# ScalarE's gate exponential moves one expert tile later and behind the token copy; VectorE writes the weight columns after the slots

## What was changed

ScalarE's `route_gate(B - 1)` moves from the start of step 3 into step 4, behind `gelu(4)` and `copy_tokens(6)` and ahead of two of the token normalizations. VectorE's `route_weights(1)`, two small instructions, moves from the start of step 4 to step 5, right behind `route_slots(1)`.

```diff
@@ scalar: step(p)
                     gelu(p)
                 if p + 2 < G:
                     copy_tokens(p + 2)
+                if p == 4:
+                    route_gate(B - 1)
                 if 2 <= p < 6:
 
                     for i in range(2):
@@
             copy_tokens(0)
             copy_tokens(1)
             for p in range(STEPS):
-                if p == 3:
-                    route_gate(B - 1)
                 step(p)
@@ vector: within(p, place)
                     add_bias(1)
                     route_pick(b, 2)
                     route_pick(b, 3)
-                elif (p, place) == (4, 0):
-                    route_weights(b)
                 elif (p, place) == (4, 1):
                     copy_normed(b, 0)
                 elif (p, place) == (5, 0):
                     route_slots(b)
+                    route_weights(b)
                 elif (p, place) == (6, 0):
```

## The program it belongs to

```python
x = x + conv_ref(ln_c(x), conv_W, conv_b)          # logits, row/column logsumexp, plan @ v
t = to_tokens(x)
xf = ln_t(t)
gate_logits = xf @ Wg + bg
top_w, top_i = jax.lax.top_k(gate_logits, 2)
top_w = jax.nn.softmax(top_w, axis=-1)             # the gate weights of this change
w_dense = jnp.sum(jax.nn.one_hot(top_i, E) * top_w[..., None], axis=1)
for e in range(E):                                 # E = 8, D = 128, hidden 512
    h = jax.nn.gelu(xf @ W1[e] + b1[e], approximate=False)
    out = out + w_dense[:, e:e+1] * (h @ W2[e] + b2[e])
t = t + out
```

## Baseline

| | before |
|---|---|
| time, median of 3 runs | 219.49 us |
| profiled execution's own time | 219.49 us |
| its span | 217.6 us |
| TensorE busy | 204.1 us (94%) |
| VectorE busy | 133.5 us (61%) |
| ScalarE busy | 127.1 us (58%) |
| GpSimd busy | 83.9 us (39%) |
| chain that ended last: PE, DVE, issue, ACT | 78%, 13%, 5%, 2% |
| TensorE's granted clock by 40 slices | 9 (90% or more), but 6 and 7 in slices 23 and 24 (119.7 to 130.6 us) |

### Its profile

One profiled execution on the slowest core, in us unless ns is written; L12 is line 12 of the kernel. 1 busy time (PEld: TensorE's weight loads), 2 busy tenths in 40 slices (PEclk: granted clock), 3 DMA queues, 4 the chain that ended last, 5 costly groups with the idle time before them and its releaser, 6 DMA issues.

```text
span 217.6 us, 4574 instructions
## 1 busy us (share of the span) xinstructions
PE 204.1 (94%) x1340; PEld 168.2 (77%) x1340; DVE 133.5 (61%) x412; ACT 127.1 (58%) x352; POOL 83.9 (39%) x169
## 2 busy tenths in 40 slices
PE   8979997999999987899997799999999999999994
PEld 4428883646477766565597799999999999999894
DVE  0397969597578996967478364333333346566733
ACT  2753786946314675644644656666776666676550
POOL 8700000000003137772003347777777777554000
PEclk9999999999999999999999679999999999999999
DMA  5999999400000001112640011114652181112252
GB/s 148 273 189 151 236 347 386 145 0 0 3 0 0 0 17 49 49 61 59 137 111 14 27 35 52 52 52 118 155 145 89 48 243 51 41 36 89 90 164 96
DMA packets 26679, 21.54 MB, mean 99 GB/s; under 512 B 3840, under 2 KB 22528, under 8 KB 26656
## 3 DMA queue, kind: packets, MB, share of 16 engines
q1 hardware_dynamic: 23712, 16.30, 30.4%
q0 software_dynamic: 2368, 4.89, 6.7%
q10 hardware_dynamic: 576, 0.08, 0.2%
HBM read 11.21 MB, written 10.04 MB: 98 GB/s over the span
## 4 chain that ended last, share of the span: by engine, by line
PE 78%; DVE 13%; issue 5%; ACT 2%; DVEq 0%; POOL 0%; ACTq 0%; POOLq 0%
PE ps_s L702 19%; PE ps_s L693 18%; PE ps_o L548 12%; PE ps_s L504 5%; PE ps_s L530 5%; DVE s_rows L945 3%; PE ps_o L593 2%; PE ps_o L504 2%; PE ps_a L482 2%; PE ps_a L493 2%; PE ps_a L466 1%; PE ps_o L598 1%; DVE top_at L1060 1%; PE ps_a L583 1%; PE ps_a L682 1%
## 5 line engine op out<-in xcount | busy, mean ns | idle before, releaser
L867 ACT ACTIVATE plan<-ps_s,w_now 128x128 f32<-128x128 f32 x184 | 52.6, 370 | 33.4 <-PE ps_s L693 33.4
L442 POOL DMA_INDIRECT ys_scratch<-s_rows,qk_hi x42 | 40.8, 973 | 39.0 <-DVE s_rows L1201 31.6
L702 PE MATMUL ps_s<-w_sb,plan 128*128 x368 | 50.3, 281 | 0.2 <-ACT plan L867 0.2
L693 PE MATMUL ps_s<-xt_sb,w_now 128*128 128x128 f32 x368 | 50.0, 280 | 0.0
L702 PEld LDWEIGHTS ps_s<-w_sb,plan 128*128 128x128 f32 x368 | 46.1, 197 | 0.7 <-issue 0.4
L693 PEld LDWEIGHTS ps_s<-xt_sb,w_now 128*128 128x128 f32 x368 | 45.7, 195 | 0.6 <-DVE w_now L1124 0.2
L1201 DVE TENSOR_TENSOR s_rows<-ps_s,b_sb 128x128 f32<-128x128 f32 x46 | 13.4, 292 | 42.7 <-PE ps_s L702 42.2
L436 POOL DMA_INDIRECT xs_scratch<-seeds,slot_of x32 | 30.8, 964 | 19.2 <-issue 11.6
L548 PE MATMUL ps_o<-plan,vs_sb 128*128 128x512 f32 x64 | 30.5, 598 | 2.2 <-ACT plan L798 1.8
L775 ACT ACTIVATE plan<-s_rows,row_min 128x1024 f32<-128x1024 f32 x16 | 18.4, 1151 | 15.7 <-DVE s_rows L945 15.4
L798 ACT ACTIVATE plan<-negz,col_min 128x1024 f32<-128x1024 f32 x16 | 18.3, 1143 | 12.5 <-PE ps_o L548 8.2
(11 more groups left out here) (168 smaller groups left out, 261.6 us busy)
## 6 DMA issues: line engine op xcount, KB each, us to landing
w_sb<-w SPq DMA_DIRECT2D x2, 2048.0 KB, 16.7
qk_hi<-xs_scratch SPq DMA_DIRECT2D x23, 65.5 KB, 2.3
qk_hi<-xs_scratch SPq DMA_DIRECT2D x23, 64.5 KB, 2.1
x_sb<-x SPq DMA_DIRECT2D x4, 256.0 KB, 4.6
ys_scratch<-zeros SPq DMA_DIRECT2D x1, 1024.0 KB, 10.3
negz<-ys_scratch SPq DMA_DIRECT2D x4, 256.0 KB, 3.7
lse_bc<-ys_scratch SPq DMA_DIRECT2D x4, 256.0 KB, 4.1
xs_scratch<-negz SPq DMA_DIRECT2D x1, 786.0 KB, 16.5
```

Of the source, the lines that this page charges most:

```text
L442: pool.indirect_dma_start((ys0_dram, ys1_dram)[g // TB], bass.IndirectOffsetOnAxis(xs_sb[:, g % ROWS, C:C + 1].bitcast(I32), 0), ys_sb[:, ...
L693: mm = pe.matmul(ps_h[:, g % 2, tile(k)], w1_now[:, g % RING, tile(k)], xt_sb[:, g % 2, :], start=True, stop=True)
L702: mm = pe.matmul(ps_y[:, g % 2, :], act_g[:, g % 4, tile(k)], w2_sb[:, bass.ds(expert[g], 1), k, :].rearrange("p o c -> p (o c)"), start=( ...
L867: ins = act.activation(act_g[:, g % 4, tile(k)], ps_h[:, g % 2, tile(k)], ACT.Gelu, bias=w1_now[:, g % RING, H + k:H + k + 1])
```

## Forecast, written ahead of the run

TensorE was taken to set the pace in the expert loop; 2.34 us of idle time plus 3.4 us of clock, together some 5.7 us, all on the chain, gave 213.8 us, range 212.6 to 217.0.

## Measured

Change in run time: -3.0%.

The kernel after takes 213.52 us, median of 5 runs (213.42 to 213.81), against 219.49 us before (still the median with two further runs, now 219.30 to 222.45): a ratio of 0.9701 (95% interval 0.9641 to 0.9762), 5.97 us less. The profiled execution took 213.42 us, its span is 211.5 us. The traces of both kernels lie within 0.2 us of each other up to step 3, so that times on their scales can be compared directly.

What follows compares the result with a forecast made beforehand.

Steps and rivals of the forecast that it cites:

- The idle time goes.: Step 3: gelu(3) starts near 116.6 us, the token copy ends near 117.9, so TensorE's 2.34 us of idle time go.
- If TensorE stays busy, the clock holds, another 3.4 us.: Behind TensorE's idle time: 7.60 us at a granted clock of 0.55 become about 4.2 us at full clock, 3.4 us saved.
- No new wait for the ranks.: The ranks need VectorE's selection, done at about 119.2 us, when TensorE would still be in outputs(3).
- Slots 3.5 us and the scatter 3 us earlier, the weights 0.4 us of VectorE.: Slots some 3.5 us earlier, weights costing VectorE 0.4 us before the next weight copy, GpSimd's scatter about 3 us earlier.
- the tail follows: At the kernel's end, the tail was to follow TensorE; no size of its own given.
- A new wait near step 7: Strongest opposite case: TensorE waits for VectorE's later weight copy, clock falls again, 220.5 us; no chance of its own given.
- the clock falls all the same: Only the idle time is saved, about 217 us; called more likely than the new wait near step 7, no number given.

## Looking back

### Why the prediction was right

The time fell by 5.97 us, from 219.49 to 213.52 us; the forecast was 213.8 us. **The cause:** ScalarE runs its instructions in order, and the gate function (for this batch a tanh, not the exponential of the title), which had to wait for VectorE until 119.33 us, stood ahead of a gelu whose input, the product hidden(3), was ready at 116.44 us. Behind that gelu came a token copy that TensorE needs. The kernel before (start, duration, engine, line, operation, count):

```profile
115.38 1.06 PE L693 MATMUL ps_s<-xt_sb,w_now 128*128 128x128 f32 x8
...
119.45 1.13 ACT L867 ACTIVATE plan<-ps_s,w_now 128x128 f32<-128x128 f32 x4
...
120.45 0.29 ACT L860 ACTIVATE xt_sb<-ps_o 128x128 f32<-128x128 f32 x1
```

So TensorE stood idle for 2.34 us, and then ran the next piece of work (a transpose, one tile's second product, the small products that rank batch 1's tokens, and the next tile) at a mean granted clock of 0.55, in 7.64 us instead of the 4.01 us that it takes now. Moving the gate function one tile later removes both: 2.34 + 3.63 = 5.97 us. The two profiled executions differ by 6.07 us; that the sum meets the difference of the medians to the last digit is chance. The Trainium skill (PSUM — Partial Sum Buffer, "Engine vs sequencer instructions") has ScalarE's queue as strictly first in, first out; the trace of before agrees, with the ready gelu started at 119.45 us, behind the gate function at 119.33.

- **"The idle time goes."** Right. The gelu starts at 116.32 us (forecast 116.6), the copy ends at 117.63 (117.9), and TensorE goes from hidden(4) into the next transpose without a gap; it is busy for all of the 2.40 us in which it had worked for 0.06 us.
- **"If TensorE stays busy, the clock holds, another 3.4 us."** Right. The piece is 3.63 us shorter; 3.24 us of that are the clock. The other 0.39 us, a slower start of TensorE behind the gap, are not in the forecast's sum of 5.7 us; that the sum comes near all the same is in part luck, as the forecast put the clock 0.16 us too high. That it was the idle time, and not something else in that stretch, is shown by the kernel before with ten products that nothing reads put into TensorE's gap: ScalarE waited as long as ever, the clock stayed at 1.00, the piece took 4.40 us, and the kernel took 216.33 us beside 219.98 us for the kernel before on the same chip, 3.65 us less by the medians. In the kernel before the clock was at 0.50 from 121.3 us on, ahead of the ranks' small products at 122.69 us, so these did not bring it down. The Trainium skill (TensorE: Matmul & The Clock Gate, "What's actually happening") has two levels for the clock, 1.2 and 2.4 GHz; the trace agrees, with a granted clock of 0.50 in the low stretch and 1.00 on either side of it.
- **"No new wait for the ranks."** Right: VectorE's selection of the experts is done at 119.04 us, and the ranks start at 119.14 us, behind outputs(3), without idle time of TensorE.
- **"Slots 3.5 us and the scatter 3 us earlier, the weights 0.4 us of VectorE."** Sizes off, with no effect. The slots end 4.06 us earlier; the two weight instructions lie between 122.75 and 123.31 us, 0.56 us with the gap between them; GpSimd's scatter starts at 123.59 us instead of 127.66, 4.07 us earlier. The next weight copy ends at 123.75 us, ahead of hidden(7) at 124.13 us. GpSimd starts its last result scatter at 194.70 us instead of 200.79 us: the tail follows.
- **"A new wait near step 7" and "the clock falls all the same"**, the ways to 220.5 and to 217 us, did not come: TensorE is busy for all of the 31.5 us from 118.5 to 150.0 us, and the granted clock is 9 tenths or more in all 40 slices.

What the forecast did not part is which half of the change does it. On a chip where the kernel before took 219.98 us, ScalarE's move alone, with VectorE's weight columns back at their old place, gave 213.86 us, and the columns waited for nothing, since the gate function ends at 119.97 us there and VectorE comes to them at 120.20 us. Beside ScalarE's move, VectorE's part is neutral. Of ScalarE's move, most is the way out from ahead of the gelu: behind the copy but still in step 3 the kernel took 214.94 us, 5.04 us less than before. There TensorE still waits 0.83 us for the token normalizations behind the gate function. One tile later that wait is gone too, and the exact place in step 4 matters little: at its start, ahead of the next gelu, the kernel took 214.07 us.

### What to carry to other kernels

Look for an instruction that waits on an engine with slack while later instructions of the same engine, already ready, are needed by the pacing engine; the sign in a trace is an idle bracket on both engines at one place, and the cure is to move that instruction behind the work that is ready, as late as its own reader allows. Price the pacing engine's idle time with the stretch behind it, since a fallen clock cost more here (3.24 us) than the idle time (2.34 us). Where the wait can't be moved, filling TensorE's gap with products that nothing reads still gave back 3.65 us by the medians.

### What the runs showed of the hardware

The clock fell after idle time of 2.34 us on TensorE, and not at once: the granted clock was still 1.00 up to 121.29 us, 0.4 us into the next work. It was then 0.50 until 128.0 us, though TensorE was busy throughout, and 1.00 again from 128.2 us: the lower and the upper of its two levels. Without the idle time, in the kernel after, the same products, the ranks' small ones among them, ran at 1.00.

The loss may differ from run to run. Of seven runs of the kernel before beside the experiments, five had a mean clock of 0.984 over the span and took 219.49 to 220.45 us; two had 0.977 and took 221.29 and 221.87 us. There is no trace of the two, so it stays open where they lost more.

In the traces the clock stayed at 1.00 behind shorter idle time: 1.55 us ahead of 12.43 us and 1.09 us ahead of 37.17 us in the kernel before, and 0.83 us ahead of the ranks in the kernel with the gate function behind the copy in step 3. One of the four timed runs of that last kernel, however, took 217.46 us with a mean clock of 0.992 over the span, beside 214.66 to 215.19 us at 0.999 or 1.00 in the others. There is no trace of that run, so it stays open whether the clock fell at that gap.
